# Placing the sums of a graph layer with two float32r matmuls in place of one fp32 matmul

## What was changed

ScalarE now copies the group's slots from PSUM into a float32r tile (`high_slots`), which rounds them. VectorE subtracts this part from the slots in PSUM and writes the rest as a second float32r tile (`low_slots`). The one-hot matrix is written as float32r. TensorE places the two parts with two accumulating matmuls in place of one fp32 matmul. The two slot tiles have a single buffer each where `slots` had two, so the copy of a group waits for the placement of the group before it. The split on VectorE stands at the end of the iteration of the quad that closes the group, and both the placement and the reuse of the PSUM bank now wait for it.

```diff
@@ TensorE, sum_quad
                 if opens and g >= BANKS:
-                    pe.wait_ge(slots_copied, g - BANKS + 1)
+                    pe.wait_ge(slots_split, g - BANKS + 1)
@@ TensorE, place_group
-                pe.wait_ge(slots_copied, g + 1)
+                pe.wait_ge(slots_split, g + 1)
                 if g > 0:
                     pe.wait_ge(added, 2 * g)
-                pe.matmul(ps[:, PLACE_BANK, :], place_hot[0:rows, g % 2, :], slots[0:rows, g % 2, :],
-                          start=True, stop=True).then_inc(placed, 1)
+                pe.matmul(ps[:, PLACE_BANK, :], place_part[0:rows, g % 2, :], high_slots[0:rows, :], start=True, stop=False)
+                pe.matmul(ps[:, PLACE_BANK, :], place_part[0:rows, g % 2, :], low_slots[0:rows, :],
+                          start=False, stop=True).then_inc(placed, 1)
@@ ScalarE, copy_slots
                 act.wait_ge(summed, QUADS_TO[g])
-                if g >= 2:
-                    act.wait_ge(placed, g - 1)
-                act.copy(slots[0:rows, g % 2, :], ps[0:rows, g % BANKS, :]).then_inc(slots_copied, 1)
+                if g > 0:
+                    act.wait_ge(placed, g)
+                act.copy(high_slots[0:rows, :], ps[0:rows, g % BANKS, :]).then_inc(slots_copied, 1)
@@ VectorE
             def stage_group(g):
                 own = own_of(g)
-                dve.tensor_scalar(place_hot[:, g % 2, :], iota_ps, slot_place[:, own:own + 1], None,
+                dve.tensor_scalar(place_part[:, g % 2, :], iota_ps, slot_place[:, own:own + 1], None,
                                   ALU.is_equal).then_inc(place_ready, 1)
...
+            def split_slots(g):
+                rows = LAST_ROWS if own_of(g) == GROUPS - 1 else P
+                dve.wait_ge(slots_copied, g + 1)
+                dve.tensor_tensor(low_slots[0:rows, :], ps[0:rows, g % BANKS, :], high_slots[0:rows, :].bitcast(F32),
+                                  ALU.subtract).then_inc(slots_split, 1)
@@ VectorE, dense_layer, end of the iteration of quad q
                     for tile in splits_at(layer, q):
                         low_part(layer, tile)
+                    if n + 1 == QUADS_TO[g]:
+                        split_slots(g)
@@ VectorE, first_layer, end of the iteration of quad q
                     build(q)
                     for k in splits0_at(q):
                         low0(k)
+                    if q + 1 == QUADS_TO[g]:
+                        split_slots(g)
```

More of the change, by code:

```diff
@@ L321, in gcn_three_layers_resnorm @@
         y0_rows = sb("y0_rows", [P, 4, D], F32R)
-        sb("below_dense", [P, STORE_QUADS * CPQ * P - y_words], F32)
+        hots_at = RING_QUADS * CPQ * WIDE
+        slots_at = hots_at + 2 * P
+        sb("wide_hots", [P, hots_at], F32)
+        place_part = sb("place_part", [P, 2, P], F32R)
+        high_slots = sb("high_slots", [P, D], F32R)
+        low_slots = sb("low_slots", [P, D], F32R)
+        sb("below_dense", [P, STORE_QUADS * CPQ * P - y_words - slots_at - 2 * D], F32)
         dense_last = sb("dense_last", [P, y_words], F32R)
@@ L401, in gcn_three_layers_resnorm @@
         assert LINE + FAR <= b_at
-        hots_at = RING_QUADS * CPQ * WIDE
         wide_hot = small[:, 0:hots_at].rearrange("p (q c n) -> p q c n", q=RING_QUADS, c=CPQ)
-        place_hot = small[:, hots_at:hots_at + 2 * P].rearrange("p (b n) -> p b n", b=2)
-        slots_at = hots_at + 2 * P
         slot_place = lo_f[:, CHUNKS:CHUNKS + GROUPS]
         assert CHUNKS + GROUPS <= COLS
-        slots = small[:, slots_at:slots_at + 2 * D].rearrange("p (b d) -> p b d", b=2)
         spare_at = slots_at + 2 * D
@@ L545, in gcn_three_layers_resnorm @@
         slots_copied = sem("slots_copied")
+        slots_split = sem("slots_split")
         place_ready = sem("place_ready")
```

## What the kernel has to compute

```python
def _gcn_conv(x, W, b, src, dst, norm, n_nodes):
    xw = x @ W
    msg = xw[src] * norm[:, None]
    out = jax.ops.segment_sum(msg, dst, num_segments=n_nodes)
    return out + b
...
h = _gcn_conv(x, W1, b1, src, dst, norm, n)
h = _gcn_conv(h, W2, b2, src, dst, norm, n)
h = _gcn_conv(h, W3, b3, src, dst, norm, n)
...
x = _layernorm(x + h)
```

## The kernel as it stood

| what | value |
|---|---|
| time, median of 3 runs | 2856.11 us (2846.24 to 2860.03) |
| the profiled execution's own time | 2843.02 us |
| its span | 2840.7 us |
| granted TensorE clock, mean | 0.889 |
| TensorE busy | 2145.5 us, 76% |
| VectorE busy | 1393.4 us, 49% |
| ScalarE busy | 757.4 us, 27% |
| GpSimd busy | 1687.1 us, 59% |
| DMA | mean 211 GB/s |

### Its profile

One profiled execution on the slowest core, in us unless ns is written; L12 is line 12 of the kernel. 1 busy time (PEld: TensorE's weight loads), 2 busy tenths in 40 slices (PEclk: granted clock), 3 DMA queues, 4 the chain that ended last, 5 costly groups with the idle time before them and its releaser, 6 DMA issues. The chain is left out here.

```text
span 2840.7 us, 31767 instructions
## 1 busy us (share of the span) xinstructions
PE 2145.5 (76%) x9884; PEld 1113.0 (39%) x9884; DVE 1393.4 (49%) x3559; ACT 757.4 (27%) x1479; POOL 1687.1 (59%) x1780
## 2 busy tenths in 40 slices
PE   6545666787777777767878888888578888888865
PEld 6211222333333332224444444444244455554432
DVE  7424554555555554333433433444535455555577
ACT  1502332332323332221222222223222222222221
POOL 0276666666666666536666666666466666666662
PEclk9766888999989998989999899999799999999977
DMA  6566666766677776646777777777667777777785
GB/s 232 215 181 183 201 206 201 211 199 204 204 222 224 231 228 199 197 128 199 208 206 210 207 207 232 231 218 236 186 195 215 219 219 216 226 235 229 237 272 175
DMA packets 278770, 599.37 MB, mean 211 GB/s; under 512 B 65811, under 2 KB 118992, under 8 KB 278608
## 3 DMA queue, kind: packets, MB, share of 16 engines
q0 software_dynamic: 139536, 456.33, 54.2%
q1 hardware_dynamic: 139072, 141.06, 15.2%
HBM read 531.77 MB, written 65.45 MB: 210 GB/s over the span
## 5 line engine op out<-in xcount | busy, mean ns | idle before, releaser
L952 POOL DMA_INDIRECT ring<-y_dram,kept x1734 | 1661.1, 958 | 1014.7 <-issue 467.1
L1280 PE MATMUL ps<-dense_first,wide_a 128*128 128x512 f32 x1700 | 529.4, 435 | 152.8 <-DVE acc L2089 78.4
L2089 DVE SCALAR_TENSOR_TENSOR acc<-ps,acc 128x512 f32<-128x512 f32 x442 | 305.1, 690 | 555.2 <-remote 236.7
L1166 PE MATMUL ps<-ring,onehot 128*32 128x512 f32 x3468 | 504.7, 653 | 10.6 <-DMA ring<-y_dram,kept 9.8
L1280 PE MATMUL ps<-dense_next,wide_a 128*128 128x512 f32 x1224 | 399.8, 438 | 147.8 <-DVE acc L2089 64.0
L1280 PEld LDWEIGHTS ps<-dense_first,wide_a 128*128 128x128 f32 x1700 | 334.1, 203 | 335.9 <-issue 176.0
L1520 ACT CAST wide_a<-onehot 128x512 fp32r<-128x512 uint8 (+1 forms) x442 | 255.9, 594 | 551.6 <-remote 287.0
L1280 PEld LDWEIGHTS ps<-dense_next,wide_a 128*128 128x128 f32 x1224 | 238.4, 203 | 300.5 <-issue 161.2
L1862 DVE TENSOR_TENSOR onehot<-ps,kept 128x128 f32<-128x128 f32 x438 | 124.9, 286 | 387.1 <-remote 241.2
L1238 PE MATMUL ps<-ring,onehot 128*128 128x392 bf16 x544 | 154.0, 369 | 206.2 <-DVE ring L2041 112.4
L1889 DVE SCALAR_TENSOR_TENSOR acc<-ps,mask,acc 128x512 f32 x294 | 207.1, 746 | 62.5 <-issue 57.6
(11 more groups left out here) (279 smaller groups left out, 1586.0 us busy)
## 6 DMA issues: line engine op xcount, KB each, us to landing
ring<-y_dram,kept POOLq DMA_INDIRECT x1734, 5.0
onehot<-a_dram SPq DMA_DIRECT2D x408, 64.0 KB
y_dram<-acc SPq DMA_DIRECT2D x99, 256.0 KB
a_dram<-ring SPq DMA_DIRECT2D x17, 784.0 KB
acc<-in_x_dram SPq DMA_DIRECT2D x1, 12288.0 KB
y_dram<-acc SPq DMA_DIRECT2D x12, 1024.0 KB
out_dram<-row_sb SPq DMA_DIRECT2D x48, 256.0 KB
w_sb<-in_x_dram SPq DMA_DIRECT2D x24, 256.0 KB
```

What stands on the lines that cost most here:

```text
L952: pool.indirect_dma_start(ring[:, s, :], None, y_dram[layer], bass.IndirectOffsetOnAxis(ap=rows, axis=0)).then_inc(done, 16)
L1166: mm = pe.matmul(ps[k * WIDE:(k + 1) * WIDE, g % BANKS, :], wide_hot[:, r, k, :], ring[:, r * CPQ + k, :], start=opens, stop=closes, tile_ ...
L1280: mm = pe.matmul(ps[:, bank, :], wide_a[:, n % WIDE_SLOTS, P * k:P * (k + 1)], y_parts[(TILES * (layer - 1) + tile) % YSLOTS][:, part, :], ...
L2089: dve.scalar_tensor_tensor(out=rows, in0=ps[:, DENSE_BANKS[n % 2], :], scalar=0.5, in1=rows, op0=ALU.mult, op1=ALU.add).then_inc(dense_add ...
```

## Measured

Run time stayed within half a per cent, up by 0.37%.

The changed kernel took 2859.21 us (median of 42 runs, 2845.49 to 2875.33) against 2849.86 us for the kernel before, timed beside it (42 runs): a ratio of 1.0037, 95% interval 1.0026 to 1.0047. It is slower by 0.37%, about 10 us. The time lies inside the predicted range (2790 to 2862 us), but on the other side of the time before: a gain of 31 us was forecast.

A forecast was written before the change was run, and what follows sets the result against it. TensorE was taken to set the pace over most of the kernel. Of 51 us saved in layers two and three, 60%, 31 us, came off 2856 us, with layer one counted as nothing: 2825 us, range 2790 to 2862.

The forecast's parts named there:

- TensorE sets the pace: Over most of the kernel TensorE bounds the time, busy 250.55 of 300 us in a stretch of layer two.
- 0.58 us per placement: TensorE's saving per group from two float32r matmuls: 51 us in layers two and three, 34 us in layer one.
- 60% gets through: Of the 51 us that TensorE saves in layers two and three, 31 us were to reach the kernel's end.
- The longer chain is hidden, some 5 us: The placement comes some 5 us later, after the quad's dense units and next sum, so the longer chain costs nothing.
- 0.69 us of VectorE time can delay the adds: The subtraction, 101 us over all groups, can delay dense adds and layer one's windows; gain and delay cancel in layer one.
- the slower side: VectorE holds up dense adds and window masks by 132 us against 85 saved: about 2900 us; slower by over 0.5%: 0.14.

## Looking back

### Why the prediction was wrong

**The outcome.** 2825 us was forecast, and 2859.21 us was measured against 2849.86 us before. The time fell inside the range (2790 to 2862 us) only because the range reached across the time before; the direction was wrong.

**The main cause.** The change takes work off TensorE that the end hardly depends on, and gives TensorE a new wait that the end does depend on. With the float32r matmuls alone (no split, no wait for one) the kernel took 0.9988 of the time before (0.9966 to 1.0009): the gain is not above the noise. With the old fp32 placement and nothing added but the single slot buffers, which all three of these kernels have, and 0.68 us per group of VectorE work at the split's place, for which the placement waits, it took 1.0105 (1.0085 to 1.0125). With the same VectorE work and no wait for it, 1.0007 (0.9982 to 1.0031). The changed kernel, with both, took 1.0037 (1.0026 to 1.0047). By these runs it is slower because of the placement's wait for VectorE; why it is not slower still is open, see below.

**"TensorE sets the pace": wrong, and the step that failed.** The prediction took it from TensorE being busy for 250.55 of 300 us in layer two, and from its sums hardly ever waiting for a gather. Both readings stand, but they don't say that a microsecond less of its work is a microsecond less of time. Nor is what it lacked mostly the wait for VectorE to empty a dense bank: of the 300.6 us (152.8 + 147.8) for which TensorE was idle before the dense matmuls of the two larger groups, VectorE's adds ended 142.4 us. Issuing each fp32 placement twice added 126 us to TensorE (147 times 0.86 us), and the kernel took 27 us longer (1.0096, 1.0060 to 1.0132): about a fifth got through. The 58 us taken away by the float32r pairs gave back 3 us, 10 at most.

Two things took up the rest. One is slack: TensorE goes on to wait for VectorE or ScalarE all the same. Before its dense matmuls and windows it was idle for 506.8 us in the kernel before, for 544.9 us with the pairs alone and for 439.2 us with the placement twice. The other is its clock. In the executions timed beside each other the median granted clock was 0.880 before, 0.869 with the pairs alone and 0.895 with the placement twice, and TensorE was busy at the lower of the two levels for 493.6 us with the pairs alone, against 420.1 us in the profile before and 456.0 and 469.0 us in two kernels with the old placement that were as fast (1.0007). A matmul of 512 columns takes about twice as long there (starts 0.43 us apart, against 0.23), so, as an estimate, half of the 25 to 74 us more, 12 to 37 us of the 58, were lost to the clock. How the saving divides between the two was not isolated.

The Trainium skill, Perfetto Trace Analysis, section Identifying the Most-Contended Engine, warns that "matmul busy % (`TensorMatrix` occupancy) is not a good measure of how close you are to roofline". It speaks of headroom, not of what a saving is worth. As to headroom the runs agree: with the placement twice the same 300 us of layer two held 264.15 us of busy TensorE.

**"0.58 us per placement": too large by half.** I divided the length of one fp32 pair (1.13 us) and of six float32r matmuls (1.66 us). Both hold the tail of their last matmul. Measured from the placement's start to the start of the second matmul behind it, at full clock, before has 1.19 us and the changed kernel 0.80 us: 0.39 us per group, 58 us in all, not 85.

**"60% gets through": wrong.** It was a guess without a row behind it. The runs have 3 of 58 us, over all three layers.

**"The longer chain is hidden, some 5 us": wrong, and this is where the loss comes from.** The distance from a group's last sum to its placement on TensorE says how much time there is; it doesn't say when VectorE gets to the split. VectorE works in order, and the split stood behind the bias or norm rows, the window masks and the low parts of the quad. In layer one the split began a median of 4.5 us after ScalarE's copy had ended, and in 36 of 59 groups the placement started within 0.2 us of the split's end, that is, as soon as it could. In layers two and three that held for 12 and 8 of 44 groups. All of TensorE's idle time before placements in the changed kernel stands before these 56. From 300 us on it rose from 25.6 to 78.0 us: by 25 us in layer one, 11 us in layer two and 16 us in layer three, there mostly at the end, where VectorE has the norms to do.

**"0.69 us of VectorE time can delay the adds": right in size, wrong in effect.** The split took 0.684 us a piece, 100.5 us in all. As time on VectorE it cost nothing above the noise (1.0007), and neither did VectorE's wait for ScalarE's copy (1.0007, 0.9989 to 1.0026). The prediction named the slower side by this way, VectorE blocked and busy, with 2900 us; what it missed was the one wait that counts, TensorE's.

**Not DMA.** With gathers of a quarter of the bytes (75 GB/s in place of 207 in layer two) the kernel took 0.9965 (0.9942 to 0.9989) of the time before. Traffic is worth about 10 us (3 to 16).

**What stays open.** With the split moved to the front of VectorE's order in that quad, TensorE's idle time before placements fell to 36.8 us from 300 us on, near that of before (25.6), and the kernel still took 1.0044 (1.0024 to 1.0063). So the long waits before placements can be taken away and the loss stays. VectorE's idle time before the split rose from 14.1 to 37.4 us, and its other work was put back; that this is what used up the gain was not isolated. Nor was it tested how the 0.55% (some 16 us) between the split with the fp32 placement (1.0092) and the changed kernel (1.0037) comes about. By these ratios the cheaper matmuls are worth more where the placement is late than where it isn't (0.12%), which would fit less slack behind a late placement; the intervals are wide, and the two were not timed beside each other.

### What to carry to other kernels

Before you trade work between engines, ask what the end depends on: issue the instruction that you want to make cheaper twice, and see how much of its time arrives. Here that was a fifth of what was added; of what was taken away even less arrived, so take it as the most to hope for and not as a price. A new operation costs little by its own length on an engine with room; it costs by its place in that engine's order, if an in-order queue elsewhere waits for it, so read from the timeline when the engine comes to that place, not only how long the chain is. Putting it first in that order is no sure remedy: here it took the wait off TensorE and put other VectorE work back, and the time stayed. Two other ways were not tried here: to let the engine that made the input do the operation, or to consume its result a stage later.

### What the runs showed of the hardware

- A busier TensorE was granted somewhat more clock. Timed on the same chip, the median granted clock was 0.895 with the placement twice (0.891 to 0.904 in 5 executions; 2238.6 us busy in the profile), 0.880 in the kernel before (0.873 to 0.892 in 16) and 0.869 with the float32r pairs alone (0.867 to 0.874 in 10; 2099.9 us busy). In the two profiles compared above, the changed kernel has 768.4 us of the span at the lower of the two levels and the kernel before 632.5 us. So work taken from TensorE between waits is in part taken back by a lower clock. The Trainium skill, TensorE: Matmul & The Clock Gate, Part 1: The HAM clock gate, has the idle array throttled to half its clock and released by activity; the order of these kernels agrees.
- An fp32 matmul of 128x512 holds TensorE for 0.86 us at full clock where a float32r pair takes 0.47 us (0.86 less the 0.39 us that the exchange saved), so the pair, with its second weight load, is 1.8 times as fast; the prediction had counted on 2 (1.13 against 0.55 us).
- Other engines can see a matmul's completion later than its record ends, here by 2.5 us. In the timeline of the changed kernel in layer one, the dense unit ahead of the sum at 867.00 has its last matmul at 866.68 with 0.40 us, and the first wait of ScalarE for that unit's semaphore ends at 869.62. The profile has ScalarE's idle time of 6.05 us there as "remote". An idle time that begins with such a delay can't be read as the cost of the matmul named in the row; the cause of the delay is open. In this example it also made VectorE late: the split stood behind low parts that waited for ScalarE.
